# Windowed attention in a fused language-model kernel: turned head results move to the projection's PSUM bank, softmax weights get a third buffer, their transposes a second, and the gate's logits run one slot later

## The diff under test

- The turned results `ps_oT` leave the bank of `mix` (`ps_x`) for the projection's bank (`ps_c`). `mix` no longer waits for `oT_lo`; `turn_o` stands after `turn_probs` and waits for the two units of its own tile only. It and its neighbours take new waits for the bank's other users.
- The softmax weights `s` have three buffers, and their transposes `pT` two. `o`'s second buffer and the band constants take over other space.
- `logits` and `gate_exp_of` run at r of 13 and 17, not 12 and 16; the gate's five parts and the routing run one slot later.
- VectorE's `oT_low` stands later in its slot.

```diff
-FIRST_SLOT, ROUTE_SLOT, SCATTER_SLOT = -5, 8 * SEQS + 14, 8 * SEQS + 18
+FIRST_SLOT, ROUTE_SLOT, SCATTER_SLOT = -5, 8 * SEQS + 15, 8 * SEQS + 19
...
-        s = [sb(f"s{i}", [P, HC, P]) for i in range(2)]
-        pT = sb("pT", [P, HC, P])
+        s = [sb(f"s{i}", [P, HC, P]) for i in range(3)]
+        pT = [sb(f"pT{i}", [P, HC, P]) for i in range(2)]
...
-        o = [sb(f"o{i}", [P, KD, P]) for i in range(2)]
+        o = [sb("o", [P, KD, P]), both.zeros[:, :].rearrange("p (k t) -> p k t", k=KD)]
...
-        ps_oT = ps_x[:, T // 2:T].rearrange("p (k t) -> p k t", k=KD)
+        ps_oT = ps_c[:, T // 2:T].rearrange("p (k t) -> p k t", k=KD)
...
             def pT_copy(w, n):
                 act_e.wait_ge(pT_ps, 8 * w + n + 1)
-                wait(act_e, o_ps, 8 * w + n)
+                wait(act_e, o_ps, 8 * w + n - 1)
...
-                    if r in (12, 16):
-                        gate_exp_of(w, (r - 12) // 4)
+                    if r in (13, 17):
+                        gate_exp_of(w, (r - 13) // 4)
...
             def subtract_max(w, n):
                 dve.wait_ge(negmax_ready, 8 * w + n + 1)
-                wait(dve, pT_ps, 8 * w + n - 1)
+                wait(dve, pT_ps, 8 * w + n - 2)
...
-                for w, r in active(slot):
-                    if r in (6, 8, 10, 12):
-                        oT_low(w, (r - 6) // 2)
                 if slot == -2:
                     widen_bv()
...
                 for w, r in active(slot):
+                    if r in (6, 8, 10, 12):
+                        oT_low(w, (r - 6) // 2)
                     if r in (11, 15):
                         yT_low(w, (r - 11) // 4)
                 for w, r in active(slot):
-                    if r - 17 in range(5):
-                        gate(w, r - 17)
+                    if r - 18 in range(5):
+                        gate(w, r - 18)
...
-            def mix(w, n, slot):
+            def mix(w, n):
...
-                wait(pe, oT_lo, tiles_turned(slot))
...
             def turn_o(w, i):
-
-                pe.wait_ge(o_ready, min(8 * w + 2 * i + 3, UNITS * BATCH))
-                wait(pe, oT_lo, 4 * w + i)
+                pe.wait_ge(o_ready, 8 * w + 2 * i + 2)
+
+                wait(pe, h2_ready, 4 * w + i)
+                if i == 0:
+                    wait(pe, gate_exp, 2 * w - 1)
+                if i == 1:
+                    wait(pe, yT_lo, 2 * w)
+                    if w == SEQS + 1:
+                        pe.wait_ge(step_done, gate_begin(SEQS - 1) + GATE_OPS + ROUTE_PARTS[0])
+                if i == 2:
+                    wait(pe, gate_exp, 2 * w)
+                if i == 3:
+                    pe.wait_ge(yT_lo, 2 * w + 1)
...
                 pe.wait_ge(oT_lo, 4 * w + i + 1)
-
-                if i == 0 and w == SEQS + 1:
-                    pe.wait_ge(step_done, gate_begin(SEQS - 1) + GATE_OPS + ROUTE_PARTS[0])
-                if i in (0, 2):
-                    wait(pe, h2_ready, 4 * w + i)
-                else:
-                    wait(pe, gate_exp, 2 * w + (0 if i == 1 else 1))
...
             def logits(w, j):
                 pe.wait_ge(yT_lo, 2 * w + j + 1)
+                pe.wait_ge(h2_ready, 4 * w + 4 if j == 0 else min(4 * w + 6, 4 * BATCH))
...
                 for w, r in active(slot):
-                    if r in (6, 8, 10, 12):
-                        turn_o(w, (r - 6) // 2)
                     if r in (7, 9, 11, 13):
                         project_out(w, (r - 7) // 2)
                 if unit(slot - 2):
                     turn_probs(*unit(slot - 2))
+                for w, r in active(slot):
+                    if r in (6, 8, 10, 12):
+                        turn_o(w, (r - 6) // 2)
```

More of the change, by code:

```diff
@@ L982, in attention @@
         ident, xn = both.ident, both.y
-        band = sb("band", [P, 3, P])
         band_r, ident_r = sb("band_r", [P, 3, P], F32R), sb("ident_r", [P, P], F32R)
@@ L1011, in attention @@
         vw = sb("vw", [P, NWIN, HEADS, HS])
-        s = [sb(f"s{i}", [P, HC, P]) for i in range(2)]
-        pT = sb("pT", [P, HC, P])
+        s = [sb(f"s{i}", [P, HC, P]) for i in range(3)]
+        pT = [sb(f"pT{i}", [P, HC, P]) for i in range(2)]
         inv = sb("inv", [P, HC])
-        o = [sb(f"o{i}", [P, KD, P]) for i in range(2)]
+        o = [sb("o", [P, KD, P]), both.zeros[:, :].rearrange("p (k t) -> p k t", k=KD)]
+        band = pT[1][:, 0:3, :]
         bv_wide, bo, bias_sum = s[0][:, 0:KD, :], *(s[1][:, 2 * i:2 * i + 2, :].rearrange("p a b -> p (a b)")
@@ L1102, in active @@
         def active(slot):
-            return [(w, slot - 8 * w) for w in range(BATCH) if -9 <= slot - 8 * w <= 21]
+            return [(w, slot - 8 * w) for w in range(BATCH) if -9 <= slot - 8 * w <= 22]
         def unit(n):
             return (n // UNITS, n % UNITS) if 0 <= n < UNITS * BATCH else None
-        def tiles_turned(slot):
-            return min(max((slot - 6) // 2 + 1, 0), BATCH * TT)
         block = ctx.enter_context(nc.Block())
@@ L1131, in load_to_go @@
                 sp.dma_start(to_go[w % 2], y_dram[w, :, :, :]).then_inc(to_go_in[w % 2], 16)
-            for dst, name in ((band[:, :, :], "band"), (hmask[:, :], "hmask"),
+            for dst, name in ((band, "band"), (hmask[:, :], "hmask"),
                               (before4[:, :, :], "before4"), (before16[:, :, :], "before16"),
@@ L1273, in exp @@
                 act_e.wait_ge(less_max, 8 * w + n + 1)
-                act_e.activation(s[n % 2][:, :, :], s[n % 2][:, :, :], ACT.Exp).then_inc(probs, 1)
+                weights = s[(8 * w + n) % 3]
+                act_e.activation(weights[:, :, :], weights[:, :, :], ACT.Exp).then_inc(probs, 1)
             def pT_copy(w, n):
                 act_e.wait_ge(pT_ps, 8 * w + n + 1)
-                wait(act_e, o_ps, 8 * w + n)
-                act_e.activation(pT[:, :, :], ps_p[:, :, :], ACT.Copy).then_inc(pT_ready, 1)
+                wait(act_e, o_ps, 8 * w + n - 1)
+                act_e.activation(pT[n % 2][:, :, :], ps_p[:, :, :], ACT.Copy).then_inc(pT_ready, 1)
             def oT_high(w, i):
@@ L1365, in widen_bv @@
                 dve.wait_ge(consts_in, 16 * 8)
-                dve.tensor_copy(band_r[:, :, :], band[:, :, :]).then_inc(band_ready, 1)
+                dve.tensor_copy(band_r[:, :, :], band).then_inc(band_ready, 1)
                 dve.tensor_copy(ident_r[:, :], ident[:, :]).then_inc(band_ready, 1)
@@ L1394, in subtract_max @@
                 dve.wait_ge(negmax_ready, 8 * w + n + 1)
-                wait(dve, pT_ps, 8 * w + n - 1)
-                dve.tensor_tensor(s[n % 2][:, :, :], ps_s[:, :, :], negmax[:, n % 2, :].unsqueeze(2).broadcast_to([P, HC, P]),
+                wait(dve, pT_ps, 8 * w + n - 2)
+                dve.tensor_tensor(s[(8 * w + n) % 3][:, :, :], ps_s[:, :, :], negmax[:, n % 2, :].unsqueeze(2).broadcast_to([P, HC, P]),
                                   ALU.add).then_inc(less_max, 1)
@@ L1679, in turn_probs @@
                 for h in range(HC):
-                    m = pe.transpose(ps_p[:, h, :], s[n % 2][:, h, :], ident[:, :])
+                    m = pe.transpose(ps_p[:, h, :], s[(8 * w + n) % 3][:, h, :], ident[:, :])
                 m.then_inc(pT_ps, 1)
@@ L1704, in mix @@
                     for b in range(2):
-                        m = pe.matmul(ps_o[QB * b:QB * b + QB, h, :], pT[:, h, QB * b:QB * b + QB],
+                        m = pe.matmul(ps_o[QB * b:QB * b + QB, h, :], pT[n % 2][:, h, QB * b:QB * b + QB],
                                       vw[:, 2 * i + b, HC * c + h, :], start=True, stop=True)
@@ L1739, in turn_y @@
                     pe.wait_ge(h2_ready, min(4 * w + 5, 4 * BATCH))
+                    pe.wait_ge(gate_exp, 2 * w + 1)
                 turn(y, j, ps_yT).then_inc(yT_ps, 1)
@@ L1757, in count_rows @@
                 if g < SETS - 1:
-                    pe.wait_ge(h2_ready, 4 * (SEQS * g + SEQS + 1))
+                    pe.wait_ge(yT_lo, 2 * (SEQS * g + SEQS + 1))
                 else:
@@ L1794, in _ @@
                 if unit(slot - 3):
-                    mix(*unit(slot - 3), slot)
+                    mix(*unit(slot - 3))
                 for w, r in active(slot):
@@ L1798, in _ @@
                         turn_y(w, (r - 11) // 4)
-                    if r in (12, 16):
-                        logits(w, (r - 12) // 4)
+                    if r in (13, 17):
+                        logits(w, (r - 13) // 4)
     return signals
```

## What the kernel has to compute

```python
def _L0_attn_ref(x, Wq, bq, Wk, bk, Wv, bv, Wo, bo):
    ...
    q = (x @ Wq + bq).reshape(B, S, nh, hd)
    k = (x @ Wk + bk).reshape(B, S, nh, hd)
    v = (x @ Wv + bv).reshape(B, S, nh, hd)
    scores = jnp.einsum('bqhd,bkhd->bhqk', q, k) / jnp.sqrt(jnp.asarray(hd, x.dtype))
    band = jnp.abs(idx[:, None] - idx[None, :]) <= half_w
    scores = jnp.where(band[None, None, :, :], scores, -jnp.inf)
    attn = jax.nn.softmax(scores, axis=-1)
    out = jnp.einsum('bhqk,bkhd->bqhd', attn, v).reshape(B, S, Hs)
    return out @ Wo + bo
...
    scores = jax.nn.sigmoid(x @ w_gate.T)
    group_scores = jax.lax.top_k(sv, 2)[0].sum(-1)
    top_groups = jax.lax.top_k(group_scores, TOPK_G)[1]
    ...
    _, idx = jax.lax.top_k(masked, TOPK)
```

## Where the time went without the edit

| what | value |
|---|---|
| median of three runs | 2805.12 us |
| the profiled execution | 2802.04 us (span 2800.1 us) |
| TensorE busy, whole span | 2531.7 us (90%) |
| VectorE / ScalarE / GpSimd busy | 2051.1 (73%) / 1314.4 (47%) / 1448.5 us (52%) |
| `mix` matmuls, 1850 to 2370 us | 77.1 us busy, 35.4 us idle ahead of them |
| transposes of softmax weights, same stretch | 69.9 us busy, 11.5 us idle ahead |
| transposes of attended tiles, same stretch | 13.6 us busy, 29.5 us idle ahead |
| VectorE's subtraction of the maximum, same stretch | 59 times, 1225 ns each, 52.5 us idle ahead, 52.2 of it put down to the turned weights' matmuls |

### One profiled run, no edit

How to read it: one execution, slowest core, us unless ns; L and a number is a source line. 1 busy time by engine, 2 the same in 40 slices (tenths; PEclk the granted TensorE clock), 3 DMA queues, 4 the chain that set the end, 5 groups by cost and what they waited for, 6 DMA issues and landing times. The chain is left out here.

```text
span 2800.1 us, 57975 instructions
## 1 busy us (share of the span) xinstructions
PE 2531.7 (90%) x20168; PEld 2298.2 (82%) x20168; DVE 2051.1 (73%) x5262; ACT 1314.4 (47%) x2229; POOL 1448.5 (52%) x1326
## 2 busy tenths in 40 slices
PE   3999999999999999999999999788888787389997
PEld 3899989998999899989998998677777676389896
DVE  5877787778777877787778777465666765556878
ACT  2555555555555555555555554253333332155542
POOL 7555665556555655565557555341111155271545
PEclk8999999999999999999999999888888887599999
DMA  5110011101110111011100001120001012496754
GB/s 125 67 45 30 20 59 43 41 12 52 46 45 19 52 45 45 20 52 46 45 19 22 16 35 51 48 70 24 24 24 39 24 71 78 155 313 199 246 177 160
DMA packets 130736, 189.21 MB, mean 68 GB/s; under 512 B 13680, under 2 KB 105200, under 8 KB 130544
## 3 DMA queue, kind: packets, MB, share of 16 engines
q1 hardware_dynamic: 116720, 148.87, 15.9%
q0 software_dynamic: 13824, 37.77, 4.6%
HBM read 85.92 MB, written 74.97 MB: 57 GB/s over the span
## 5 line engine op out<-in xcount | busy, mean ns | idle before, releaser
L318 POOL TENSOR_TENSOR hid_lo<-hid,hid_hi 128x512 fp32r<-128x512 f32 x384 | 512.5, 1348 | 51.0 <-ACT hid_hi L413 50.2
L408 ACT ACTIVATE hid<-ps_hid,b 128x512 f32<-128x512 f32 x384 | 264.6, 689 | 424.7 <-PE ps_hid L36 346.5
L34 PE MATMUL ps_hid<-w_hi,hid_lo 128*128 128x256 f32 x1536 | 448.4, 292 | 3.6 <-POOL hid_lo L318 3.6
L35 PE MATMUL ps_hid<-w_lo,hid_hi 128*128 128x256 f32 x1536 | 436.0, 284 | 0.0
L36 PE MATMUL ps_hid<-w_hi,hid_hi 128*128 128x256 f32 x1536 | 435.1, 283 | 0.0
L340 POOL TENSOR_TENSOR rs<-ve,minus_half 128x1 f32<-128x1 f32 x192 | 130.9, 682 | 510.8 <-DVE ve L611 510.3
L34 PE MATMUL ps_hid<-h1T_hi,w_lo 128*128 128x512 f32 x768 | 307.1, 400 | 10.4 <-ACT hid L408 8.3
L34 PEld LDWEIGHTS ps_hid<-w_hi,hid_lo 128*128 128x128 f32 x1536 | 295.2, 192 | 15.3 <-issue 11.2
L35 PE MATMUL ps_hid<-h1T_lo,w_hi 128*128 128x512 f32 x768 | 302.7, 394 | 0.0
L36 PE MATMUL ps_hid<-h1T_hi,w_hi 128*128 128x512 f32 x768 | 301.3, 392 | 0.0
L35 PEld LDWEIGHTS ps_hid<-w_lo,hid_hi 128*128 128x128 f32 x1536 | 295.4, 192 | 0.0
(11 more groups left out here) (289 smaller groups left out, 7171.8 us busy)
## 6 DMA issues: line engine op xcount, KB each, us to landing
hraw<-state SPq DMA_DIRECT2D x48, 512.0 KB, 3.0
sorted_x<-zeros SPq DMA_DIRECT2D x20, 1024.0 KB, 5.4
f_xb<-sorted_x SPq DMA_DIRECT2D x80, 256.0 KB, 4.2
sorted_z<-f_zb SPq DMA_DIRECT2D x80, 256.0 KB, 2.9
w_raw<-in_w SPq DMA_DIRECT2D x12, 1024.0 KB, 10.1
w_raw<-in_moe SPq DMA_DIRECT2D x48, 128.0 KB, 2.4
y_dram<-a_y SPq DMA_DIRECT2D x8, 512.0 KB, 3.1
w_raw<-y_dram SPq DMA_DIRECT2D x8, 512.0 KB, 6.5
```

The source lines that it names most:

```text
L34: pe.matmul(out, a[1], b[0], start=first, stop=False)
L35: pe.matmul(out, a[0], b[1], start=False, stop=False)
L318: pool.tensor_tensor(hid_lo[:, f, :], hid[f % 2][:, :], hid_hi[:, f, :].bitcast(F32), ALU.subtract).then_inc(hid_lo_ready, 1)
L408: act.activation(hid[f % 2][:, :], ps_hid[f % 2][:, :], ACT.Relu, bias=b1[:, f:f + 1]).then_inc(hid_ready, 1)
```

## Forecast, written ahead of the run

The prediction took TensorE to bound the attention stage, the only one touched. It summed 76 us of removed waits - 16 new stall - 2 drain + 9 clock = 67 us saved, so 2738 us, between 2705 and 2772.

## Measured

Run time went down by 3.1%.

The changed kernel takes 2716.63 us (median of four runs, 2715.20 to 2721.91) against 2805.36 us for the kernel before: a ratio of 0.9687, 95% interval 0.9669 to 0.9704, 88.7 us less. The profiled execution took 2717.54 us.

A forecast was written before the change was run, and what follows sets the result against it.

The forecast's parts named there:

- TensorE bounds the stage: Attention stage: in stretches of 70 us TensorE is busy 60.3 and 59.6 us, VectorE only 40.9 and 44.4.
- The three waits, 76 us, go: TensorE's idle time ahead of mix (35.3 us), tile's turn (29.5) and weights' turn (11.5) is removed, 76.3 us.
- A third weights buffer ends VectorE's wait, so the scores are released earlier: Attention: VectorE's wait inside the subtraction, 1.38 us in one slot, ends, so the next scores are released earlier.
- New waits on the projection's bank are mostly met: Attention: these waits are for work of the slot before, with scores and weights' turn between; no size given.
- the rival: Projection's bank becomes a lock-step: 32 tile's turns wait some 3 us each, 96 us, about 2834 us; chance of slower 0.04.
- The gate's second part costs 12 to 20 us: VectorE's 3.0 us of gate operations fall later, delaying division and maximum: 1.5 to 2.5 us per sequence, 12 to 20 in all.
- A clock gain of 9 us: Attention: the granted clock of 0.87 may rise as gaps close; 2% of about 440 us busy time, 9 us.
- One more slot in the drain, 2 us: End of the attention stage: the drain is one slot longer, costing some 2 us.

## Review

### Why the prediction was right, and where its steps were wrong

The forecast was faster, 2738 us with a range of 2705 to 2772; measured were 2716.6 us. Direction and range held; the terms of the sum held only in part.

**Main cause.** Attention's mix waited for the turned tile to be read out of the PSUM bank that the two shared, and the tile's turn waited for the next unit's division. In the stage these waits were 35.3 and 27.7 us, and the change took them to 0.9 and 0.4 us. With them went much of the time at which TensorE was held at 1.2 GHz, and that was the larger gain: of the stage's 82.7 us, 31.4 are idle time and 51.3 are faster matmuls. With the bank, the tile's place in the slot and the later logits changed alone, and the old number of buffers, the kernel took 2725.8 us against 2802.4 us, 76.6 of the 88.7 us. How much of this is the bank's and how much the tile's later place was not measured. The three weights buffers and two transposed ones alone took it to 2760.9 us, but most of that gain is the same one, since on top of the bank they add only 9 to 13 us. The Trainium skill, "PSUM — Partial Sum Buffer", section "PSUM bank collisions raise a hardware error", says that two engines must not touch one bank's quadrant at once, which is why the shared bank needed its wait; no run here tried it without.

**"TensorE bounds the stage": held.** TensorE was busy 446.9 of 532.8 us before and 395.6 of 450.1 us after, for the same 5635 matmuls.

**"The three waits, 76 us, go": two went, the third grew.** Over the stage the mix's wait fell from 35.3 to 0.9 us and the tile's from 27.7 to 0.4 us. The wait for the copy of the transposed weights, which a second buffer was to end, went from 13.5 to 30.8 us. The single buffer was not its cause: the wait stayed at 13.5 us with the buffers changed alone, and was 31.7 us with the old buffers and the rest of the change. ScalarE ran the copy at the start of a slot, behind evictions that wait for TensorE's last work of the slot before. With the copy moved ahead of them that wait vanished and the kernel took 2708.9 us, 7.7 less, as 18.7 us came back as other waits. All idle time of the stage fell by 31.4 us, less than half of the 76 counted.

**"A third weights buffer ends VectorE's wait, so the scores are released earlier": the first half held.** VectorE's wait ahead of the subtraction, 53.8 us in the stage, was gone. But TensorE's wait for that subtraction ahead of the scores grew from 6.9 to 19.0 us.

**"New waits on the projection's bank are mostly met": held.** The tile's turn waited 0.4 us in the whole stage, and the gate's turn and logits on that bank 3.2 us, so the rival, in which the bank's four users wait for each other in a ring and each tile's turn loses 3 us, did not come.

**"The gate's second part costs 12 to 20 us": not seen as a wait of its own.** It does fall where it was said to, and the division comes after it. But in the slot that was looked at, TensorE was already held 2.6 us by ScalarE's copy, which stood behind four normalisations, 2.06 us in all. TensorE's waits for VectorE's subtraction were 19.0 us, 9.3 of them a single stall from the routing's third part. The 9.7 us that are left bound what of the gate's cost shows in this wait.

**"A clock gain of 9 us": the term that was badly mis-sized.** It was 51.3 us, the fall of busy time for the same matmuls, and the larger part of the stage's 82.7 us. Time at the lower clock fell from 158 to 43 us, where the forecast took 2% of the busy time. The size could be read from the profile before: a granted clock of 0.85 to 0.87 says that TensorE spends 26 to 30% of the time at half speed. That the clock hangs on where TensorE stands still is shown by added work. On the kernel with the buffers alone, 30 groups of eight extra transposes gave 2751.1 us when placed in the mix's wait and 2779.7 us in the other slots, where they shortened the tile's wait by as much. Idle time was 61 us in both, and time at the lower clock 54 and 102 us. Not every fall follows a wait: two of the 11 that were left came after at least 8 us without a gap, and their cause is open.

**"One more slot in the drain, 2 us": 0.8 us** (67.4 to 68.2 us).

Two errors of opposite sign cancelled in part: too much idle time was taken as won (76 - 16 = 60 against 31), and too little clock (9 against 51). That the range held is therefore partly luck.

### What to carry to other kernels

Where the granted clock is well under 1 in a stage that TensorE bounds, price a short wait at more than its length: here 31 us less idle time came with another 51 us of faster matmuls. When a wait is removed, look at which instruction stands in front of the next releaser in its engine's queue; here a second buffer did not help a copy that was queued behind the last evictions of the slot. And two cures for one loop overlap: the bank's part of the change gave 76.6 us alone, the buffers 41.5, and both together 88.7.

### What the runs showed of the hardware

Before the change, three waits of 0.94, 1.25 and 0.94 us in one slot, and 2 us of unbroken work behind them, came ahead of a fall to the lower clock, and the same 32 score matmuls went from 1.10 to 1.99 us. After the change the clock also fell once behind 10 us of work at full clock without a gap. The same idle time can hold TensorE at the lower clock for very different times: with the same extra transposes (some 28 us, estimated as 240 at 0.12 us) in one set of slots or the other, the stage had 61 us of idle time both times, but 54 or 102 us at the lower clock and 429.9 or 448.2 us of busy time. Extra work in a wait was nearly free here: 2751.1 us with it and 2760.9 without, though the intervals overlap and a gain is not shown. The kernel with the buffers alone also varied more than the others, 2751.6 to 2773.0 us over four runs, its whole-span granted clock between 0.958 and 0.952, with the fastest run at the highest; the changed kernel kept within 6.7 us.
